# An attention and expert kernel on one core: a batch's sixteen row transfers handed out two or three per kind of score tile instead of in one run

### Which function is being tuned?

```python
h = layernorm(x) * (1 + ca) + sa
x = x + ga * attention(h)                 # 16 heads of 8, causal, softmax over 1024 keys
h = layernorm(x) * (1 + cb) + sb
probs = softmax(h @ router.T)             # 8 experts
topk_probs, selected = top_k(probs, 2)
slot = rank of the assignment within its expert; keep = slot < capacity
expert_inputs[expert * capacity + slot] = h[token]
out[token] += weight * (pre(h) * silu(gate(h))) @ post
x = x + gb * out
```

### What does the change do?

The function `scatter` is cut in two: `scatter_ready` holds the waits, `scatter_rows(first, last)` issues the transfers numbered first to last - 1. In a mixed group m = 3 the waits stand behind the mask of kind 2 as before, and then a table `PACE` hands out 3 transfers there, 2 behind each of kinds 3 to 7, and 3 behind kind 8. In kinds 3, 4, 5 and 6, which have no mask, GpSimd now waits for the kind's last exponential before it issues the two. Batch 3's sixteen still go out together.

```diff
+PACE = [0, 3, 5, 7, 9, 11, 13, 16]
...
-            def scatter(b):
+            def scatter_ready(b):
...
                 pool.sem_inc(pool_waited, 1)
-                for t in range(BT):
-                    for k in range(2):
-                        nc.gpsimd.indirect_dma_start(
-                            slot_rows, bass.IndirectOffsetOnAxis(ap=idxb[:, k, t:t + 1], axis=0),
-                            rows[:, k, t, :], None, bounds_check=SLOTS - 1, oob_is_err=False).then_inc(scattered, 16)
+
+            def scatter_rows(first, last):
+
+                for i in range(first, last):
+                    t, k = divmod(i, 2)
+                    nc.gpsimd.indirect_dma_start(
+                        slot_rows, bass.IndirectOffsetOnAxis(ap=idxb[:, k, t:t + 1], axis=0),
+                        rows[:, k, t, :], None, bounds_check=SLOTS - 1, oob_is_err=False).then_inc(scattered, 16)
...
-                        if mix and m == 3:
-                            scatter(b - 1)
+                    if mix and m == 3:
+                        if kind == 2:
+                            scatter_ready(b - 1)
+                        if kind >= 2:
+                            if not MASKED[kind]:
+                                pool.wait_ge(exped, n * NKU + GH * kind + GH)
+                                pool.sem_inc(pool_waited, 1)
+                            scatter_rows(PACE[kind - 2], PACE[kind - 1])
                 if mix and m == 3:
 
                     pool.wait_ge(scattered, b * (32 * BT))
...
-            scatter(NB - 1)
+            scatter_ready(NB - 1)
+            scatter_rows(0, 2 * BT)
```

### What does the profiler show before the change?

The page is one execution under the profiler, slowest core; times in us unless marked ns, Lnnn a source line. Parts: engine busy times, 40 slices in busy tenths (PEclk is TensorE's granted clock), DMA queues, the critical chain, the costliest instruction groups (busy, mean ns, idle before and its releaser), DMA issues.

```text
span 971.3 us, 17136 instructions
## 1 busy us (share of the span) xinstructions
PE 729.5 (75%) x5876; PEld 395.5 (41%) x5876; DVE 567.2 (58%) x1066; ACT 460.5 (47%) x903; POOL 394.0 (41%) x432
## 2 busy tenths in 40 slices
PE   4654888888978747879876897975306999999960
PEld 2331233333423212334321342321304889889850
DVE  6859578888878925787763787720512333333314
ACT  2440467767756515756533765563103444444420
POOL 5550121113432341253151343255460677777762
PEclk9875599999979757998865998795656999999985
DMA  4255633451100111001010100000014454443326
GB/s 119 78 170 166 120 72 70 89 104 35 35 16 21 46 33 37 19 17 35 28 38 15 33 3 2 1 21 26 0 39 110 85 89 87 86 86 38 28 28 178
DMA packets 68177, 55.97 MB, mean 58 GB/s; under 512 B 7040, under 2 KB 58752, under 8 KB 68096
## 3 DMA queue, kind: packets, MB, share of 16 engines
q1 hardware_dynamic: 54528, 45.40, 17.9%
q0 software_dynamic: 13568, 9.51, 7.0%
HBM read 29.19 MB, written 25.31 MB: 56 GB/s over the span
## 4 chain that ended last, share of the span: by engine, by line
PE 58%; DVE 12%; ACT 9%; issue 7%; DMA 5%; another core or an unknown queue 4%; POOL 3%; SPq 2%; DVEq 0%; ACTq 0%; POOLq 0%
PE psum L847 15%; PE psum L832 13%; PE psum L1047 11%; PE psum L1071 7%; ACT prob_all L1189 7%; PE psum L807 5%; DVE mx L1381 2%; DMA k_parts<-prob_all 2%; PE psum L856 2%; DVE xn L1322 1%; PE psum L815 1%; SPq L365 1%; POOL slot_rows L622 1%; PE psum L885 1%
## 5 line engine op out<-in xcount | busy, mean ns | idle before, releaser
L1189 ACT ACTIVATE prob_all<-psum 128x512 f32<-128x512 f32 x576 | 318.0, 598 | 247.0 <-PE psum L832 205.7
L1381 DVE TENSOR_REDUCE mx<-psum 128x2 f32<-128x1024 f32 (+3 forms) x384 | 347.3, 953 | 141.4 <-PE psum L815 58.4
L832 PE MATMUL psum<-stack 51*128 51x512 bf16 (+3 forms) x768 | 199.9, 362 | 83.9 <-ACT prob_all L1189 64.0
L637 POOL TENSOR_SCALAR_AFFINE_SELECT prob_all<-prob_all 128x512 f32<-128x512 f32 x128 | 79.0, 635 | 395.5 <-ACT prob_all L1189 395.5
L807 PE MATMUL psum<-stack 48*128 48x512 bf16 (+3 forms) x768 | 165.6, 370 | 20.5 <-DVE mx L1381 11.7
L847 PE MATMUL psum<-prob_all,vst 128*32 128x512 f32 (+3 forms) x1536 | 180.2, 570 | 0.3 <-POOL prob_all L637 0.2
L725 POOL DMA_INDIRECT sums<-ys,dest_of x80 | 124.0, 1550 | 80.9 <-ACT ys L1251 53.0
L832 PEld LDWEIGHTS psum<-stack 51*128 51x128 bf16 x768 | 49.3, 96 | 256.2 <-ACT prob_all L1189 189.6
L1747 DVE TENSOR_TENSOR hid<-psum,hT 128x512 f32<-128x512 f32 (+1 forms) x96 | 57.1, 602 | 93.5 <-ACT hT L1244 66.4
L815 PE MATMUL psum<-mask_k,mask_q 64*128 64x64 bf16 x1024 | 78.0, 202 | 7.2 <-issue 7.2
L1071 PE MATMUL psum<-early,hid 128*128 128x128 f32 x640 | 75.2, 275 | 0.0
(11 more groups left out here) (178 smaller groups left out, 684.9 us busy)
## 6 DMA issues: line engine op xcount, KB each, us to landing
slot_rows<-fill SPq DMA_DIRECT2D x4, 1300.0 KB, 11.2
vals<-slot_rows SPq DMA_DIRECT2D x8, 650.0 KB
stack<-q_parts SPq DMA_DIRECT2D x32, 96.0 KB
stack<-k_parts SPq DMA_DIRECT2D x32, 96.0 KB
xs<-x SPq DMA_DIRECT2D x4, 512.0 KB, 6.3
stack<-q_parts SPq DMA_DIRECT2D x32, 64.0 KB
stack<-k_parts SPq DMA_DIRECT2D x32, 64.0 KB
early<-w1T SPq DMA_DIRECT2D x8, 256.0 KB
```

The source lines that it names most:

```text
L637: ins = nc.gpsimd.affine_select(out=v, in_=v, compare_op=ALU.is_ge, fill=0.0, base=0, pattern=[[0, GH], [1, P]], channel_multiplier=-1)
L832: mm = nc.tensor.matmul(psum[:, KB[s % 2], col:col + w], kst[buf][r, hp, kb * P:kb * P + P], qst[buf][r, hp, qc * 512 + q0:qc * 512 + q0 + ...
L1189: nc.scalar.activation(probs[kind % NP][:, h, :], psum[:, KB[s % 2], :], ACT.Exp, scale=SCALE).then_inc(exped, 1)
L1381: ins = nc.vector.tensor_reduce(mx[:, part, :, hp, i], psum[:, QB[u % 2]:QB[u % 2] + 2, col:col + w], AX.X, ALU.max)
```

### How fast was the old version?

| what | value |
|---|---|
| runs of the kernel, median of 3 | 979.72 us (968.63 to 982.14) |
| the profiled execution's own time | 973.02 us |
| its span | 971.3 us |
| granted TensorE clock, mean | 0.840 |
| busy share: PE, DVE, ACT, POOL | 75%, 58%, 47%, 41% |
| indirect transfers of rows (L622) | 64, mean 981 ns on GpSimd |

### What was predicted before the run?

Bound: a chain led by TensorE (58%), with 40.3 us of unnamed stalls tied to dense GpSimd transfers. 973.0 - 40.3 + 8.4 + 4.1 + 1.2 + 1.7 = 948.1 us, plus 2 for the median: 950 us, range 931 to 982 us.

### Did it help?

The kernel now needs 2.8% less time.

The changed kernel takes **952.63 us**, median of 4 runs (947.29 to 962.14), against 979.3 us for the kernel before (4 runs, 968.63 to 982.14). The ratio is **0.972, 95% interval 0.967 to 0.977**. The profiled execution took 952.5 us, 20.5 us under the 973.0 us of the one before.

A forecast was written before the change was run, and what follows sets the result against it.

The forecast's parts named there:

- Step 1: In the m = 3 groups, broken-up runs remove 40.3 us of stalls and 8.4 us come back: -31.9 us.
- brake: In the m = 3 groups, a stalled ScalarE gives no exponentials, so GpSimd issues nothing; ScalarE wakes 3.7 us after the last start.
- Step 2: Four added GpSimd waits in each of three m = 3 groups, covered by 15.44 us idle before kind 7's mask: cost nothing.
- Step 3: Last three transfers and their landing wait move behind the last mask, freeing GpSimd 5.1 us later: +4.1, +1.2 and +1.7 us.
- Tail: At the tail, bias rows and gathers wait for the last three transfers to land: +4.1 us.
- Jump back: At the loop's jump back, three transfers may hold TensorE's instructions: bounds 0 and 3.4 us, middle taken, +1.7 us.
- Where the loop is left: At the loop's exit, the landing wait delays kind 0's mask, then the next ones catch up: +1.2 us.
- Step 4: Batch 3's sixteen transfers, in one run after attention, stay unchanged: 0 us.
- The last term: Over the whole kernel, 2 us added to 948.1 us for the runs' median against the profile.
- The beat isn't the cause: Rival: m = 3 stalls come from something else, such as instruction fetches, and stay; 980 us, chance 0.16 for 968 to 985.
- A stall with each pair: Rival: in m = 3 groups each pair stops ScalarE; 1026 us, or 1006 where the clock holds; chance 0.10 above 985.
- more than forecast: Rival: no m = 3 stall and no jump cost, 938 us; a higher clock too, 931 us; chance 0.12 below 938.

The follow-up runs named there:

- clumps of five: The kernel before, with eleven small GpSimd operations in two pauses splitting each run of sixteen transfers into 5, 5 and 6: 975.87 us, ratio 0.995.
- threes: The changed kernel with three transfers behind kinds 4, 5 and 6 and none behind kind 8: 957.9 us, ratio 0.977 to the kernel before.
- the versions with the moved wait: The changed kernel, landing wait moved ahead of the row buffer's next write: 949.06 us; also tail transfers behind its first work: 944.01; also gaps inside pairs: 942.05.

### Why the prediction came out

950 us was forecast, 952.63 measured, by the mechanism named. But the terms of the sum did less well than the sum, and part of the agreement is luck.

**Step 1, the broken runs: right in kind, too small.** All 40.3 us of unnamed waits left the chain, and the first m = 3 group became as short as without transfers. The groups lost 17.5 and 16.0 us, more than the 8 to 15 that I had named as a sign. The 8.4 us that I took for a stall behind the first five transfers of each group didn't come on ScalarE in any of the three profiles of the change. But it can come: with the same code there, two later versions have it, 1.79 and 1.87 us in one, 1.76 in the other, and clumps of five with others 5 us behind bring 1.8 and 3.0. (My own working of 2.8 us had a slip: the stall began 0.93 us behind the fifth start by the rows, 501.23 against 500.30, not 1.4.) Nor is five a fixed number. In the third group the first pair hardly finds a wait, so that seven transfers stand in a row, in the second repeat at steps of 1.27 to 1.39 us from 628.11 to 635.88, and no "remote" wait of ScalarE comes there; before, nine had started when it stopped.

The "brake" that I saw in the waits had no stall to act on in these groups, and it isn't needed: a plain gap, with no wait, ends the stalls too.

**Step 2, the waits: 0, right.** GpSimd waits 1.47 and 2.67 us for ScalarE, under cover. That cover is real: with it eaten by pauses, TensorE waited 12.17 us for a mask.

**Step 3, the three last transfers.** *Tail:* +4.1 forecast, 9.48 - 5.33 = 4.15 us measured between the last masks and the turn. The parts are right as well: GpSimd was to be free 5.1 us behind the last mask, and the bias rows start 5.08 us behind it (653.61 against 648.53). TensorE's row is

```profile
656.79 1.94 PE L874 MATMUL psum<-identf,xn 128*128 128x128 f32 x8 [4.38 <-POOL xn L685]
```

*Jump back:* +1.7 forecast, +2.0 in the group's length, but this is a hit by luck. The group is 37.3 us long without any transfer, 36.7 with threes, where nothing stands behind the last mask, and 37.2, 39.5 and 36.7 us in the three profiles of the change; the 35.2 us of before had the higher clock. TensorE's wait on "issue" is 4.22 us before, 4.37 without transfers, and 3.65, 3.03 and 4.80 with the three. So no run shows a cost of the three transfers there. By the Trainium skill ("Runtime: NRT & Kernel Launch", Instruction fetch mechanics) a taken branch to a page that isn't loaded waits for its fetch. A wait on "issue" at the only jump back stands in each of these profiles, which agrees; the longer wait that I read from the rule, up to 3.4 us more, did not come.

*Where the loop is left:* **this is the step that failed.** "+1.2 us; the next ones catch up", I wrote; it was +8.8 us in the profiled execution, and 6.7 and 9.5 us in the two repeats. I took the landing at 2.28 us, from a place where nothing else moves. Here it took 6.23 us, beside 0.48 MB of stack loads that SP starts at the same boundary. There is also the one stall that is left, 3.71 us of ScalarE, and behind the two the clock at 0.50 for 6 us. The threes, with nothing behind the last mask, show the place without all this: 32.4 us.

How these share the 8.8 us isn't settled in full. TensorE was busy 29.98 us over that group in place of 26.81, for the same work at a clock of 0.83 in place of 0.96: 3.2 us are the clock. The other 5.6 us are idle time. In the versions with the moved wait the group's length follows the clock: 33.9 us at 0.95, 34.1 at 0.90, 39.3 at 0.78; the idle time in it is 6.7, 5.5 and 6.8 us. Whether the clock falls after a stall of 3 to 4 us there differs from one execution to the next, and why is open.

**Step 4, batch 3's run: 0 forecast, +0.9 us** from its start to the end.

Against the sum: -24.9 us was forecast for the profiled execution, -20.8 us of span came. The m = 3 groups gave back 17.5 + 16.0 + 7.6 = 41.1 us and not 31.9, 9.2 more; the exit cost 7.6 us too much, and the two all but cancel. The rest, +1.5 at the start and -3.8, +2.6, +2.4 and +1.8 with the clock, has no step. The last term, 2 us because the median of the runs should lie above the profile, has nothing to show for it: the median is 952.63 us and the profiled execution 952.5.

**The rivals.** "The beat isn't the cause" would have left the stalls: they go with the dense beat, and part of them comes back with threes. The Trainium skill ("DMA: Bandwidth & Descriptors", Queues, rings and completion order) says that a DMA engine takes turns between its queues at every packet. The run with dropped rows doesn't contradict the rule; it shows that the step from it to "spacing gives nothing" was wrong, since the stall is there in full with the engines busy 1.7%. "A stall with each pair" did not come, as no pair stalls; its germ is seen with threes (13.6 us). Of "more than forecast" the stall's half came true and the clock's half did not: it is 0.841 over the run, as it was at 0.840.

**Not settled.** The records name no resource for the stall; "remote" and "unknown queue" is all they say of it. TensorE doesn't stop at once with ScalarE and VectorE. It goes on with the mask products of the row scores, one or two at a time and with gaps; in the kernel before, in the second stall, in order of time:

```profile
512.27 0.21 PE L815 MATMUL psum<-mask_k,mask_q 64*128 64x64 bf16 x1 [1.17 <-issue]
513.68 0.22 PE L815 MATMUL psum<-mask_k,mask_q 64*128 64x64 bf16 x1 [1.21 <-issue]
```

"issue" says that it waited for nothing that the profile shows. That looks like instructions or their signals coming late, but it is argued, not shown. The loading of instructions, one of the rivals, wasn't tested by a run, but the traces narrow it. Loads on the instruction queues are recorded at 339.2, 339.9 and 342.2 us and at 501.6 and 502.1, about where the first two stalls begin, and then none until 372.1 and 533.9, though the stalls last to 356.9 and 518.1. Without transfers the same loads come (338.4 and 339.1 us) and nothing stops. With threes a stall begins at 348.6 and in the run with clumps at 354.3 with no load in the 3 us before. So the long stalls aren't loads seen under way, and a recorded load isn't needed for a stall to begin; whether one is held up before the trace shows it stays open. So does whether plain transfers in place of indirect ones would do the same.

Behind sixteen the wake-up comes 3.7 us behind the last start, behind the clumps 2.0 us, at the exit mostly 2.1 to 2.6 us, and with threes 0.4 us. Together with the growth of the stall as the beat goes below 1.67 us this looks like something that fills up and drains, but that too is argued.

### What carries over to other kernels?

When several compute engines stand at once and no engine or named queue released them, look for a dense run on GpSimd: indirect transfers of 128 rows each at a beat of 1.28 or 1.46 us stopped them here, and at 1.67 us they didn't. The count matters less surely: a stall began behind three close together in one place (five had gone 3.4 us before them), and none behind seven in another. Such transfers belong spread between the work that GpSimd has to do anyway, not in a lump and not with padding that makes that work late. And price a transfer's landing from the place where it will stand: 2.3 us alone became 6.2 us beside another queue's loads, so what waits for a landing goes behind the work that doesn't need it.

### What did the runs show that I had not expected?

- Indirect transfers whose rows are all dropped stop the other engines as much as real ones: 42.4 against 39.6 us.
- 0.4 us of beat decides: 39.6 us of stall at 1.28 us, 22.1 at 1.46, none at 1.67.
- A hold of TensorE of a few us can cost as much again: it got half its clock for 6 us behind 4.9 idle us of 6.5 in the changed kernel, and 0.50 to 0.55 for 18 us (507 to 525) in one later version. Windows of that version (columns as above):

```profile
502.50:507.00 4.50, 1.62 (x32) 0.78 (x28) 1.73 (x3) 0.24 (x2) 2.88 (x4) 1.00 0.52 150
507.00:513.00 6.00, 5.36 (x34) 2.22 (x34) 3.33 (x5) 3.63 (x7) 1.22 (x2) 0.55 0.14 44
...
519.00:525.00 6.00, 6.00 (x52) 2.69 (x48) 4.34 (x5) 3.29 (x7) 1.22 (x1) 0.53 0.00 0
```
